# A two-layer attention and expert kernel on eight cores: first transfers regrouped, transposes ahead of keys, bias sums behind VectorE, one pattern product moved to another bank

## What was changed

- Context, key weights and the two column biases of queries and keys become one transfer on ScalarE's queue (`keys_d` into `key0`), where there were two on two queues.
- The gates are no longer a transfer of their own, but columns of the constants; identity, head mask and gates come as one transfer, second on SyncE's queue. The other constants come in two parts, behind the value weights and behind the output weights.
- ScalarE loads the table `exp_and_others` at the start, in place of a load for tanh, tanh, and the load of `natural_log_exp_and_others`. It copies the transposed tile first, then takes tanh, then the keys.
- TensorE transposes ahead of the keys; the counts of `keep_clock` there change (38, 1 and 3 become 30 and 2).
- GpSimd makes the blocks of keys before it fills the ones column of the values, does the latter in one operation, and waits for VectorE's shift of the first scores before scaling and bias sums (in the second layer for the rotated queries, before the bias sums alone); output weights are scaled before the bias is added.
- Both residual products come between the two transposes of the output. Pattern product 14 keeps its bank and has a signal of its own, and product 15 goes to bank 0.
- VectorE makes two small constant tables after the first layer, not ahead of it.

```diff
@@ -42,7 +42,7 @@
...
-IDLE = dict(start=38, keys=1, turned=3, tile=4, norm1=9, norm2=19, norm3=14, search=5, step=7, busy=3, small=4, last=5, row=4)
+IDLE = dict(start=30, keys=2, tile=4, norm1=9, norm2=19, norm3=14, search=5, step=7, busy=3, small=4, last=5, row=4)
...
@@ -53,19 +53,20 @@
 FAR = -8192.0
 
 
-C_ID, C_ONE, C_TRI, C_DIG, C_STEP, C_HM5, C_SUM, C_HM, C_IOTA, C_SEL, C_REP, C_GATE, C_END = np.cumsum(
-    [0, P, P, P, DIGITS * LV, ROUNDS * LV, NCH * H, NCH * H, HG // 2, CAP, 1, REP, 4]).tolist()
-
-ATT0 = ("WK", "BK", "BQ", "WQ", "WV", "BV", "WP", "BP")
+C_ID, C_HM, C_GATE, C_HM5, C_SUM, C_REP, C_ONE, C_TRI, C_DIG, C_STEP, C_IOTA, C_SEL, C_END = np.cumsum(
+    [0, P, HG // 2, 4, NCH * H, NCH * H, REP, P, P, DIGITS * LV, ROUNDS * LV, CAP, 1]).tolist()
+
+KEY0 = ("WK", "BK", "BQ")
+ATT0 = ("WQ", "WV", "BV", "WP", "BP")
 ATT1 = ("WK", "SK", "WV", "BV", "WQ", "SQ", "RA", "RB", "WP", "BP", "BK", "BQ", "SBK", "SBQ")
 WIDTH = dict(WK=2 * D, SK=2 * D, WQ=2 * D, SQ=2 * D, WV=2 * D, WP=2 * D, BV=D, BP=D, RA=S, RB=S, BK=2, BQ=2, SBK=2, SBQ=2)
-AT = [dict(zip(names + ("END",), np.cumsum([0] + [WIDTH[n] for n in names]).tolist())) for names in (ATT0, ATT1)]
+AT = [dict(zip(names + ("END",), np.cumsum([0] + [WIDTH[n] for n in names]).tolist())) for names in (ATT0, ATT1, KEY0)]
 PART = DC * F
 WCOLS = 2 * DC * F + FC * D
 WG, WU, WD = 0, DC * F, 2 * DC * F
 
 
-def flamingo_kernel(nc, x_d, ctx_d, gates_d, mask_d, const_d, attn0_d, attn1_d, pat_d, piw_d, pv_d, oiw_d, op_d,
+def flamingo_kernel(nc, x_d, keys_d, mask_d, const_d, attn0_d, attn1_d, pat_d, piw_d, pv_d, oiw_d, op_d,
                     gate_d, ew_d, sw_d, out_d):
     with ExitStack() as ctx:
         def sem(name):
...
@@ -154,7 +155,9 @@
         att = region("att", 11060)
         kbr = att(2 * HALF).rearrange("p (g h k) -> p g h k", g=2, k=SK)
         vblk = att(NCH * H * VW).rearrange("p (c h m) -> p c h m", c=NCH, m=VW)
-        prob = att(2 * (GK + 1)).rearrange("p (u n) -> p u n", u=2)
+        key0 = att(DC * SK + 2 * (GK + 1))
+        ctxT = key0[:, 0:DC * SK].rearrange("p (c n) -> p c n", c=DC)
+        prob = key0[:, DC * SK:].rearrange("p (u n) -> p u n", u=2)
         rows = att(2 * NCH * P + NT * D + NT * DC * P)
         pT = rows[:, 0:2 * NCH * P].rearrange("p (u c t) -> p u c t", u=2, c=NCH)
         attn = rows[:, 2 * NCH * P:2 * NCH * P + NT * D].rearrange("p (t d) -> p t d", t=NT)
...
@@ -263,6 +268,10 @@
 
         def beside(chunks):
             return 4 if chunks == 16 else 1
+
+        def pattern_out(u):
+            at = S * (u % 2) if u < 15 else 0
+            return ps[:, u // 2 % 4 if u < 15 else 0, at:at + S]
 
@@ -270,13 +279,13 @@
         @block.sync
         def _(sp):
             sp.dma_start(x_sb[:, 0], x_rows[:, 0]).then_inc(x_in[0], 16)
-            sp.dma_start(ctxT, ctx_d).then_inc(key_in, 16)
-            sp.dma_start(ident, const_d[:, C_ID:C_ONE]).then_inc(ident_in, 16)
+            sp.dma_start(cst[:, C_ID:C_HM5], const_d[:, C_ID:C_HM5]).then_inc(ident_in, 16)
             for lo, hi, landed in (("WQ", "WV", wq_in), ("WV", "WP", attn_in), ("WP", "END", wp_in)):
                 span = slice(AT[0][lo], AT[0][hi])
+                if lo == "WP":
+                    sp.dma_start(cst[:, C_HM5:C_ONE], const_d[:, C_HM5:C_ONE]).then_inc(const_in, 16)
                 sp.dma_start(att0[:, span], attn0_d[:, span]).then_inc(landed, 16)
-                if lo == "WQ":
-                    sp.dma_start(cst[:, C_ONE:C_GATE], const_d[:, C_ONE:C_GATE]).then_inc(const_in, 16)
+            sp.dma_start(cst[:, C_ONE:C_END], const_d[:, C_ONE:C_END]).then_inc(rest_in, 16)
             sp.dma_start(pat, pat_d).then_inc(pat_in, 16)
             sp.dma_start(att1, attn1_d).then_inc(attn1_in, 16)
             for j in range(4):
@@ -292,7 +301,7 @@
                 for e in experts:
                     sp.dma_start(ew[e], ew_d[e]).then_inc(ew_in[e], 16)
 
-            sp.wait_ge(ia_ps, 8)
+            sp.wait_ge(ia_ps, 9)
             load_experts(range(0, 2))
             sp.wait_ge(pr_ps, 1)
             load_experts(range(2, 7))
@@ -362,17 +371,18 @@
                 pool.tensor_tensor(xb, x_sb, bpt.unsqueeze(1).to_broadcast([P, NT, D]), ALU.add).then_inc(xb_done, 1)
 
             inv_std(0)
+            pool.wait_ge(ident_in, 16)
+            block_keys(0)
             pool.wait_ge(const_in, 16)
-            for c in range(NCH):
-                ins = pool.tensor_tensor(vblk[:, c, :, HD], sum5[:, c, :], onesf[:, 0:H], ALU.mult)
-            ins.then_inc(cleared, 1)
-            block_keys(0)
+            pool.tensor_tensor(vblk[:, :, :, HD], sum5, ones_row[:, 0:NCH * H].rearrange("p (c h) -> p c h", c=NCH),
+                               ALU.mult).then_inc(cleared, 1)
             pool.wait_ge(tanh_done, 1)
             pool.wait_ge(wp_in, 16)
             for t in range(NT):
                 pool.wait_ge(x_in[t], 16)
+            pool.wait_ge(sub_done, 1)
+            scale_out(0)
             add_bias(0)
-            scale_out(0)
             inv_std(1)
             pool.wait_ge(attn1_in, 16)
             pool.wait_ge(ia_ps, 1)
@@ -391,6 +401,7 @@
             inv_std(2)
             pool.wait_ge(x_done, 2 * NT)
             pool.wait_ge(xt_ps, 3 * NT)
+            pool.wait_ge(q_turned, 4)
             add_bias(1)
             inv_std(3)
             pool.wait_ge(xt_ps, 4 * NT)
@@ -412,11 +423,8 @@
         @block.scalar
         def _(act):
             act.dma_start(x_sb[:, 1], x_rows[:, 1]).then_inc(x_in[1], 16)
-            act.dma_start(att0[:, 0:AT[0]["WQ"]], attn0_d[:, 0:AT[0]["WQ"]]).then_inc(key_in, 16)
-            act.dma_start(gates, gates_d).then_inc(gates_in, 16)
-            act.wait_ge(gates_in, 16)
-            act.activation(tg, gates, ACT.Tanh).then_inc(tanh_done, 1)
-            act.preload_act_table_set("natural_log_exp_and_others")
+            act.dma_start(key0[:, 0:DC * SK + AT[2]["END"]], keys_d).then_inc(key_in, 16)
+            act.preload_act_table_set("exp_and_others")
 
             def copy_xt(n):
                 act.wait_ge(xt_ps, NT * n + 1)
@@ -471,17 +479,19 @@
                     copy_out(layer, t)
                 copy_x(2 * layer + 1, PROJ_BANK)
 
+            copy_xt(0)
+            act.wait_ge(ident_in, 16)
+            act.activation(tg, gates, ACT.Tanh).then_inc(tanh_done, 1)
             act.wait_ge(k_ps, 1)
             for g in range(2):
                 biased(kT[:, g], ps[:, K_BANK[0], SK * g:SK * g + SK], weights(0)[0]("BK", g), kT_done)
-            copy_xt(0)
             act.wait_ge(q_ps, 1)
             biased(q_sb[:, 0], ps[:, Q_BANK, 0:S], weights(0)[0]("BQ"), q_done[0])
             attend(0)
             copy_xt(1)
             for u in range(16):
-                act.wait_ge(ia_ps, u // 2 + 1)
-                part = ps[:, u // 2 % 4, S * (u % 2):S * (u % 2) + S]
+                act.wait_ge(ia_ps, min(u // 2 + 1, 8) + u // 15)
+                part = pattern_out(u)
                 act.activation(part, part, ACT.Gelu, accum_out=acts[:, u:u + 1]).then_inc(ia_done, 1)
 
             act.wait_ge(k_ps, 2)
@@ -657,6 +667,7 @@
                 g, t = unit(u)
                 pe.wait_ge(pt_done, 4 * layer + u + 1)
                 if u == 0:
+                    pe.wait_ge(cleared, 10)
                     pe.wait_ge(v_done, NCH * layer + NCH)
                 for c5 in V_ORDER:
                     n, (lo, hi) = CHUNK[c5], HEADS[c5] if c5 != V_ORDER[0] else (0, HG)
@@ -691,6 +702,7 @@
                     values(0)
                 scores(layer, 1)
                 if layer == 0:
+                    pe.wait_ge(const_in, 16)
                     for c5 in V_ORDER:
                         chunk_values(0, c5)
                 else:
@@ -705,9 +717,10 @@
                 turn_weights(layer, 3)
                 weigh_values(layer, 2)
                 weigh_values(layer, 3)
+                turn_out(layer, 0)
                 for t in range(NT):
-                    turn_out(layer, t)
                     residual(layer, t)
+                turn_out(layer, 1)
                 pe.wait_ge(out_scaled, layer + 1)
                 for t in range(NT):
                     project(layer, t)
@@ -735,15 +748,13 @@
 
             pe.wait_ge(cleared, 1)
             keep_clock(IDLE["start"], 0)
-            pe.wait_ge(key_in, 32)
-            keys(0)
-            keep_clock(IDLE["keys"], 0)
             pe.wait_ge(ident_in, 16)
             transpose_xn(0)
-            keep_clock(IDLE["turned"], 0)
+            keep_clock(IDLE["keys"], 0)
+            pe.wait_ge(key_in, 16)
+            keys(0)
             pe.wait_ge(wq_in, 16)
             queries()
-            pe.wait_ge(cleared, 10)
             attend(0)
             keep_clock(IDLE["norm1"], ROW_BANK)
             transpose_xn(1)
@@ -758,10 +769,11 @@
             for u in range(2, 16):
                 if u >= 8 and u % 2 == 0:
                     pe.wait_ge(ia_done, u - 6)
+                if u == 15:
```

(54 more changed lines are left out.)

## The computation

```python
x = x + tanh(g_xattn[0]) * xattn0(layernorm(x), ctx, ctx, Wq, bq, Wk, bk, Wv, bv, Wp, bp)
x = x + tanh(g_ffn[0])   * ffn0(layernorm(x), input_patterns, process_input_weights, ...)
x = x + tanh(g_xattn[1]) * xattn1(layernorm(x), ctx, ctx, ..., mask)      # rotary, masked
x = x + tanh(g_ffn[1])   * experts(layernorm(x), gate_w, Wg, Wu, Wd, Ws_g, Ws_u, Ws_d)

def xattn0(x0, x1, x2, ...):            # 16 heads of 16
    q, k, v = heads(x0 @ Wq.T + bq), heads(x1 @ Wk.T + bk), heads(x2 @ Wv.T + bv)
    attn = softmax(-0.25 * q @ k.T)
    return merge(attn @ v) @ Wp.T + bp

def ffn0(x, ...):
    input_acts = gelu(x @ input_patterns.T).mean(axis=tokens)    # 2048 patterns
    ...                                                          # top 256 of them, and on
```

## Where the time went without the edit

| | |
|---|---|
| median of 2 runs | 172.74 us (172.62 to 172.86) |
| the profiled execution's own time | 171.91 us |
| its span on the slowest core (core 1) | 170.1 us |
| spans of cores 0 to 7 | 166.2, 170.1, 166.0, 169.4, 165.9, 168.1, 168.8, 165.7 us |
| busy on core 1 | TensorE 91%, VectorE 46%, ScalarE 29%, GpSimd 14% |
| granted clock of core 1, 8 to 10 / 10 to 12 / 12 to 14 / 14 to 24 us | 1.00 / 0.64 / 0.51 / 1.00 |
| the same of core 3 | 1.00 / 0.65 / 0.50 / 1.00 |
| the same of the other cores | 1.00 throughout |
| moved by DMA | 45.66 MB, mean 268 GB/s |

### Profiler output for the unedited kernel

The page is one execution under the profiler, slowest core; times in us unless marked ns, Lnnn a source line. Parts: engine busy times, 40 slices in busy tenths (PEclk is TensorE's granted clock), DMA queues, the critical chain, the costliest instruction groups (busy, mean ns, idle before and its releaser), DMA issues.

```text
span 170.1 us, 3260 instructions; the slowest of 8 cores (165.7 to 170.1 us)
## 1 busy us (share of the span) xinstructions
PE 154.1 (91%) x1322; PEld 108.2 (64%) x1322; DVE 78.2 (46%) x281; ACT 49.2 (29%) x115; POOL 24.3 (14%) x45
## 2 busy tenths in 40 slices
PE   7949999999987899899878899999998999969982
PEld 5844798888964555665555596798886643324641
DVE  1315943400088794862787159943477122020212
ACT  3042774254520003303100112752472131211110
POOL 4247000220000000006000051001434400000000
PEclk9978999999999999999999999999999999999999
DMA  5799999999999999999999999998597039973001
GB/s 144 175 293 342 332 320 331 327 347 333 316 304 337 295 303 345 322 324 351 332 331 309 327 341 344 334 331 278 175 303 310 0 139 277 311 254 138 0 0 62
DMA packets 7534, 45.66 MB, mean 268 GB/s; under 512 B 1120, under 2 KB 2912, under 8 KB 4704
## 3 DMA queue, kind: packets, MB, share of 16 engines
q1 hardware_dynamic: 7088, 45.07, 81.0%
q10 hardware_dynamic: 432, 0.40, 0.8%
HBM read 45.20 MB, written 0.26 MB: 267 GB/s over the span
## 4 chain that ended last, share of the span: by engine, by line
PE 61%; DVE 20%; DMA 10%; issue 3%; ACT 3%; ACTq 1%; DVEq 0%; SPq 0%
PE ps L560 55%; DMA first<-in_ew 6%; DVE keep L1113 4%; DMA keep<-in_gates 4%; PE ps L652 3%; DVE keep L1129 3%; DVE keep L1126 2%; DVE keep L1236 1%; PE ps L572 1%; DVE keep L1235 1%; DVE att L1067 1%; DVE att L1118 1%; ACT L419 1%; PE ps L676 1%; DVE att L1072 1%
## 5 line engine op out<-in xcount | busy, mean ns | idle before, releaser
L560 PE MATMUL ps<-keep 128*128 128x256 bf16 (+6 forms) x431 | 49.3, 252 | 6.8 <-DVE keep L1113 4.4
L560 PEld LDWEIGHTS ps<-keep 128*128 128x128 bf16 (+2 forms) x431 | 33.0, 105 | 21.5 <-DVE keep L1113 10.1
L560 PE MATMUL ps<-keep,first 128*128 128x256 f32 (+1 forms) x80 | 17.6, 384 | 2.2 <-ACT keep L423 2.2
L560 PE MATMUL ps<-att 64*128 64x308 f32 (+4 forms) x120 | 17.8, 332 | 0.2 <-DVE att L1072 0.2
L560 PEld LDWEIGHTS ps<-keep,first 128*128 128x128 f32 x80 | 14.9, 204 | 4.4 <-issue 2.5
L560 PEld LDWEIGHTS ps<-att 128*128 128x128 f32 (+3 forms) x120 | 12.7, 184 | 2.9 <-issue 0.9
L342 POOL TENSOR_TENSOR keep<-keep 128x1 f32<-128x1 f32 x8 | 4.5, 568 | 49.0 <-DVE keep L971 49.0
L1264 DVE COPY keep<-ps 128x256 f32<-128x256 f32 x4 | 1.7, 425 | 18.0 <-PE ps L560 18.0
L560 PE MATMUL ps<-att,ffn 128*32 128x512 f32 x24 | 7.2, 594 | 1.6 <-DMA first<-in_ew 1.6
L485 ACT ACTIVATE ps<-ps 128x256 f32<-128x256 f32 x16 | 6.0, 374 | 8.3 <-PE ps L560 8.3
L1118 DVE TENSOR_TENSOR att<-keep 128x256 f32<-128x256 f32 (+3 forms) x21 | 7.9, 376 | 0.1
(11 more groups left out here) (184 smaller groups left out, 253.0 us busy)
## 6 DMA issues: line engine op xcount, KB each, us to landing
big<-in_piw SPq DMA_DIRECT2D x4, 2048.0 KB, 35.2
big<-in_ew SPq DMA_DIRECT2D x5, 1536.0 KB, 26.4
att<-in_ew SPq DMA_DIRECT2D x3, 1536.0 KB, 12.5
first<-in_ew SPq DMA_DIRECT2D x2, 1536.0 KB, 25.5
ffn<-in_ew SPq DMA_DIRECT2D x2, 1536.0 KB, 21.0
first<-in_ew SPq DMA_DIRECT2D x6, 512.0 KB, 9.0
second<-in_attn SPq DMA_DIRECT2D x1, 2052.0 KB, 22.2
first<-in_pat SPq DMA_DIRECT2D x1, 2048.0 KB, 16.0
```

Of the source, the lines that this page charges most:

```text
L560: return pe.matmul(out, lhsT, rhs, start=start, stop=stop, skip_group_check=True)
```

## A guess before measuring

The prediction took a chain at the start of the cores that end last as the bound. It summed 3.1 + 0.6 + 0.4 + 0.4 - 0.2 = 4.3 us off 172.74, giving 168.4, stated as 168.6; range 167.2 to 170.8.

## On the chip

The kernel now needs 1.1% less time.

The changed kernel takes 171.46 us (median of 18 executions, 170.25 to 173.45). Measured beside it, the kernel before had a median of 173.99. The ratio is 0.9886, with a 95% interval of 0.9853 to 0.9920. On 172.74 us that is 2.0 us less, where 4.1 was forecast.

What follows compares the result with a forecast made beforehand.

Steps and rivals of the forecast that it cites:

- core 1 taken for what bounds the time: Start: the cores ending last were bound by copy, gates wait (4.80 us), table load (1.28 us) and slow query matmuls (3.60 us).
- the 3.1 us: Start of core 1: queries would run from 9.1 to 11.1 instead of 10.66 to 14.26, 3.1 us off.
- 1.6 us were for the clock: Start of core 1: 1.6 of the 3.1 us come from the clock no longer falling to about half.
- 0.8 us at the start: Start of cores like core 2, whose clock stayed up: they gain only about 0.8 us.
- The landing of the query weights: Start: query weights, behind as many bytes as before on the same queue, land near 9 us.
- The clock falling again on a late core: Start: late key or query weights drop the clock again, 1.6 us not won, 170.3 us; within 2% had chance 0.35.
- The small gains: Behind the start, every core: 0.6 for residual products, 0.4 for GELU, 0.4 for the shift, less 0.2 us.
- the residual products: Both layers: residual matmul pairs leave the way of the projection (1.89 us), 0.3 us gained each time.
- the last GELU: Pattern stage: the last GELU no longer waits behind its pair, 0.4 us gained.
- the shift of the scores: Shift of 128x8 values, taking 0.71 us beside GpSimd's sums, should shrink by some 0.4 us.
- less 0.2: Moving GpSimd's bias sums may cost VectorE 0.2 us elsewhere.
- The gain carried to the end: After the start: later transfers have slack or are released by TensorE's progress, so the gain is carried to the end.

## Review

### Why the gain was half of what was forecast

**The main cause.** The time is that of the slowest of eight cores, and the forecast worked out its largest part on a core that had lost the clock at the start. Such a core is seldom the slowest. A fall of the clock at the start alone leaves a mean clock of 0.985 to 0.99 in the traces, and over 30 executions of the kernel before the slowest core had a mean between 0.984 and 0.993 in only 4. It was under 0.975 in 20, and every traced core as low as that had fallen to half clock in the second search, at 64 to 80 us, which the change does not touch. With ScalarE's new order alone put into the kernel before (table load first, tanh behind the copy and the keys), no core of the traced execution lost the clock at the start, and the time stayed the same (171.84 us, ratio 0.9975, 0.9940 to 1.0009). What the change gave is what it takes off cores without a fall: 2.4 us off the first core of a pair (165.9 to 163.4) but 1.4 off the second (168.2 to 166.8, and 168.6 to 167.0 on one chip alone), whose query weights land late. The comparisons of the time gave 2.0 and 1.0 us.

**What the fall in the second search does.** The slowest core was below 0.993 of the clock in 28 of 30 executions before and in all 23 after. Two more small matmuls in each round of that search, and in the rounds of any search that carry other work, took the changed kernel from 172.04 to 170.22 us, and the quickest core stayed at 163.2. So this fall made most of the slowest cores. It did so in both kernels, and it is not what halved the gain: with the same matmuls in the kernel before as well, the core of a pair that ends second is 1.5 us earlier by the change (168.8 to 167.3, over halves of the chip whose cores kept a mean clock of 0.95 or more), and 1.9 us without them.

**The step that failed first: core 1 taken for what bounds the time.** In the one execution that was traced, cores 1 and 3 lost the clock while ScalarE waited for the gates and a table load, and their eight query products took 3.6 us instead of 1.97. That was real, and for such a core the forecast was near: from core 1 before to core 0 after, the slowest of each trace, first scores came 2.8 us earlier, where 3.1 was forecast. But it was not what usually made the slowest core, so the 3.1 us did not belong in the time. Of them 1.6 us were for the clock. For a core that keeps its clock the forecast itself had only 0.8 us at the start, and 1.2 us of small gains behind it, 2.0 in all. With ScalarE's new order alone, all cores of the traced execution began their scores at 11.6 to 12.0 us at full clock, and its slowest core, 170.0 us, had lost 2.7 to 3.5 us in the second search.

**The landing of the query weights, put near 9 us, with the products from 9.1 to 11.1.** This term was mis-sized for the core of each pair that ends second. The products started at 8.1 to 9.1 us on four cores and at 9.4 to 10.6 on the other four, one of each pair. First scores came at 10.0 to 10.9 us on the former and 11.4 to 12.5 on the latter, where cores without a clock fall had 11.4 to 12.6 before. For the late core of a pair the regrouped transfers thus gained next to nothing, not 0.8 us. Nor did as many bytes as before lie ahead of the query weights on their queue: 196 KB did, after 269, while both queues together had 659 KB ahead of them, after 657. Between 6 and 8 us core 0, a late one, moved 98 GB/s with its DMA engines 95% busy, and core 1 beside it 343 GB/s. The patterns and later bulk transfers are not needed for this: with these held back until the query weights had landed, one core moved 83 GB/s in those 2 us and its neighbour 158, and they started at 11.0 and 8.1 us. The Trainium skill, in "HBM Reference", section "Specifications (TRN2)", says that the two NeuronCores of a domain share its bandwidth, about 358 GB/s each when both stream. The pairing agrees with that. The amount does not explain it, as the two together moved 441 GB/s in the first of these traces. Why one of the two is starved stays open.

**The clock falling again on a late core.** The forecast gave this as the strongest way to the other side, at 170.3 us, and it came true in part. In the first trace of the changed kernel no core lost the clock at the start. When it was run again, cores 1, 3 and 6 did, after waits of up to 2.5 us for the query weights. Core 6 then took 3.60 us for its queries and began its scores at 14.1 us, as late as core 1 had been before. So in such executions the clock loss was only moved, from the wait for the gates to the wait for the weights.

**The small gains.** Forecast were 1.2 us net: 0.3 us in each layer for the residual products, 0.4 for the last GELU, 0.4 for the shift of the scores, less 0.2. From first scores to the last transposes before the experts the slowest core took 115.6 us before and 114.7 after, 0.9 less. 0.38 of that is in the pattern stage (14.97 to 14.59 us from its first product to the search), as forecast, since the last GELU no longer queues behind its partner. 0.49 lies between first scores and the projection of the first layer. The shift of 128x8 values does take 0.17 us in place of 0.71 with GpSimd's sums behind it. The second layer shows nothing: from the end of the last GELU to those transposes the two cores take 82.97 and 82.96 us, so the 0.3 us forecast there did not come.

**The gain carried to the end.** The forecast said that later transfers have slack, or wait for TensorE anyway, so that nothing is lost. That held for cores that come first in their pair, and mostly for the others. In the traced execution the slowest core was 3.7 us ahead at 126 us, near the forecast, and only 1.2 us at the end. It waited 2.74 us instead of 1.56 for the weights of the last four experts, and its matmuls then ran at half clock for a while (1.07 us instead of 0.60 for one group). As a general cause this failed the test. Without the late expert loads in either kernel the slowest cores stayed 1.0 us apart (168.8 and 167.8). The second core of a pair pays 1.5 us for these loads before and 1.6 after.

**The clock's two levels.** The falls told of here show a granted clock of 0.50 or 0.51, which is 1.2 GHz, in the windows that lie inside them, and 1.00 around them. The Trainium skill, in "TensorE: Matmul & The Clock Gate", section "What's actually happening", has these two states, and says that the same kernel shows different numbers of slow matmuls from run to run. The traces agree with both: eight query products take 1.97 or 3.60 us, and the cores on which the search falls to half clock change from one execution to the next.

### What to carry to other kernels

Where the time is the slowest of eight cores, a sum worked out on the slowest core of one trace says what that core gains, not what the time gains: read first which events make cores slow in the other executions, by their spans and mean clocks, and count a gain only as far as it helps those. An event that makes the slowest core in both kernels does not hide the gain, it is a gain of its own to be had. If the core of a pair that ends first gains more than its neighbour, as here 2.4 against 1.4 us, look at what the neighbour waits for. Here a wait that was shortened came back on the next transfer in line, and in some executions the fall of the clock with it.

### What the runs showed that was not expected

- TensorE fell to half clock out of a stretch in which it was mostly busy: 0.77, 0.82 and 0.92 us of the three microseconds from 64 to 67 us on one core that fell at 68, and 0.77, 0.78 and 0.92 from 62 to 65 us on one that fell at 65. Much of its work there is products of 16 columns. With two more products of 256 columns a round none of the 8 traced cores fell there, and none of 32 spans had a mean clock under 0.98.
- Between 6 and 8 us the two cores of a pair moved 98 and 343 GB/s, though over the first 12 us they came to 218 and 202. The one whose input landed first (3.79 against 4.08 us) got its query weights last. The same order shows in all four pairs of that trace, but only in three of four with the bulk held back, so it is no rule.
- 24 small matmuls in front of a wait cost the quickest core 2.7 us, and the second core of a pair 0.7 us. The difference, 2.0 us, is an estimate of how long the second core had waited there; such cores waited 1.9 to 2.7 us in the first trace.
